# Local-attention layers on one Trainium2 core: a new order of every engine's steps, and the queries of a head pair held block-diagonally

### Which function is being tuned?

```python
def attn_layer(x, Wqkv, qs, ksc, Wo):          # x is shift_tokens(x) of the layer's input
    qkv = x @ Wqkv                             # 128 -> 3 * 1024
    q, k, v = split(qkv, 3, -1)                # 16 heads of 64
    q = l2norm(q) * qs; k = l2norm(k) * ksc
    q = q * cos * scale + rotate_half(q) * sin * scale
    k = k * cos / scale + rotate_half(k) * sin / scale
    out = local_attention(q, k, v)             # windows of 32 queries, 64 keys (own window and the one before)
    return out @ Wo

def ffn_layer(x, g, bln, W1, b1, W2, b2):
    xn = (x - mean(x)) / sqrt(var(x) + 1e-05) * g + bln
    a, gate = split(xn @ W1 + b1, 2, -1)       # 341 columns each
    return a * gelu(gate) @ W2 + b2

for i in range(6):
    x = attn_layer(shift_tokens(x), ...) + x
    x = ffn_layer(shift_tokens(x), ...) + x
```

### What does the change do?

Every engine's list of pieces in a step is put in a new order, with the tiles that the pieces belong to shifted (the weighing runs two tiles behind, VectorE's rotary work two ahead). On TensorE the projections, feed-forward products, output products and value products stand between transposes, scores and weighing. The queries of a head pair are stored block-diagonally (`qT` is zeroed once, and the two heads' rows go to separate columns), so a score product takes 128 rows against 64 stationary columns: 32 products a tile in place of 64. ScalarE writes each of the two query groups with two activations of 64 rows in place of one of 128. The values are shifted with 3 transfers a tile in place of 7. The first bank of the `up` products moves from the ring to `proj`. The loops below show the added lines only; the old order is in the listing above. ScalarE's loop is put in a new order in the same way and is left out here, and so are `output`, `mean`, `variance`, `spread`, `gate` and `gelu`, which only read or write other `proj` banks. `turns_of(0, k)` now waits for the square as well.

```diff
-    first = bad | ((np.arange(P)[:, None] < WINDOW) & (b < WINDOW))
+    first = bad | ((np.arange(P)[:, None] < 2 * WINDOW) & (b < WINDOW))
...
-LAST_STEP = NT + 5
+LAST_STEP = NT + 6
 
 
 def ring_order():
 
     out = []
     for g in range(-1, LAST_STEP + 1):
-        mine = [(f"T{i}", g) for i in (2,)]
-        if g % TILES == 3:
-            mine += [("up", (g - 7) // TILES)]
-        mine += [("V0", g), ("V1", g), ("T3", g), ("P0", g - 1), ("P1", g - 1), ("O0", g - 1), ("O1", g - 1),
-                 ("T0", g + 1), ("T1", g + 1)]
-        out += [(name, k) for name, k in mine if 0 <= k < (NSEQ if name == "up" else NT)]
+        mine = [("V0", g - 1), ("V1", g - 1), ("O0", g - 2), ("O1", g - 2), ("T0", g), ("T1", g), ("T2", g), ("T3", g),
+                ("P0", g - 1), ("P1", g - 1)]
+        out += [(name, k) for name, k in mine if 0 <= k < NT]
...
-        qT = sb("qT", [P, PAIRS, P])
+        qT = sb("qT", [P, PAIRS, 4, 2, WINDOW])
...
-                for dst, b, rows, src, s in ((64, 0, 64, own[0:64], 1), (0, 0, 64, own[64:P], 1),
-                                             (32, 1, 96, own[0:96], 0), (0, 1, 32, before[96:P], 0),
-                                             (0, 2, 64, own[32:96], 1), (96, 2, 32, own[0:32], 1),
-                                             (64, 2, 32, before[96:P], 1)):
-                    sp.dma_start(vmoved[dst:dst + rows, b, :, :], src[:, s, :, :]).then_inc(moved, 16)
+                for dst, rows, values in ((0, 32, before[96:P]), (32, 32, own[0:32]), (64, 64, own[32:96])):
+                    sp.dma_start(vmoved[dst:dst + rows, :, :, :], values).then_inc(moved, 16)
...
-                    mask = win_mask[k % TILES].rearrange("p (o k) -> p o k", o=1).broadcast_to([P, PAIRS, KEYS])
+                    mask = win_mask[s == 0 and k % TILES == 0].rearrange("p (o k) -> p o k", o=1).broadcast_to([P, PAIRS, KEYS])
...
-                    for b in range(2):
-                        for w in range(4):
-                            s = b ^ (w // 2)
-                            rows = slice(64 * b, 64 * b + 64)
-                            last = nc.tensor.matmul(
-                                scr[32 * w:32 * w + 32, s, p, :], qT[rows, p, 32 * w:32 * w + 32],
-                                kT[rows, p, j * P + 32 * w:j * P + 32 * w + KEYS],
-                                start=False, stop=True, skip_group_check=True)
+                    for w in range(4):
+                        s, odd = divmod(w, 2)
+                        last = nc.tensor.matmul(scr[64 * odd:64 * odd + 64, s, p, :], qT[:, p, w, :, :],
+                                                kT[:, p, j * P + 32 * w:j * P + 32 * w + KEYS],
+                                                start=False, stop=True, skip_group_check=True)
...
+            def weigh(k, half):
+
+                if half == 0:
+                    begin("O0", k)
+                    begin("O1", k)
+                    pe.wait_ge(ring_free, RING["P1", k] + 1)
+                    pe.wait_ge(moved, (k + 1) * 3 * 16)
                 banks = [ring_bank(f"O{i}", k)[:, :].rearrange("p (q k) -> p q k", q=PAIRS) for i in range(2)]
                 pe.sem_inc(pe_passed, 1)
                 last = [None, None]
-                for p in range(PAIRS):
+                for p in range(4 * half, 4 * half + 4):
                     for odd in range(2):
-                        for i in range(2):
-                            for s in range(2):
-                                b, w = s ^ i, 2 * i + odd
-                                m = (1 - odd) * 2 + b - 1
-                                v = vown[:, k % 2, 0, p, :] if m < 0 else vmoved[:, m, p, :]
-                                last[i] = nc.tensor.matmul(
-                                    banks[i][64 * b:64 * b + 64, p, 32 * odd:32 * odd + 32],
-                                    v[64 * s:64 * s + 64, :], pT[64 * s:64 * s + 64, p, 32 * w:32 * w + 32],
-                                    start=True, stop=True)
-                for i in range(2):
-                    last[i].then_inc(ring_full, 1)
+                        for s, b in ((0, 0), (1, 1), (0, 1), (1, 0)):
+                            rows = slice(64 * s, 64 * s + 64)
+                            v = vown[rows, k % 2, b, p, :] if odd else vmoved[rows, b, p, :]
+                            o = 64 * odd + 32 * b
+                            last[s] = nc.tensor.matmul(
+                                banks[s][64 * b:64 * b + 64, p, 32 * odd:32 * odd + 32],
+                                v, pT[rows, p, o:o + 32], start=True, stop=True)
+                if half:
+                    for i in range(2):
+                        last[i].then_inc(ring_full, 1)
...
             for g in STEPS:
                 j = g % TILES
                 up, rest = seq_at(g, 7), seq_at(g, 8)
+                if rest is not None:
+                    proj_emptied(1, g)
+                    feed_up(proj_bank(1, 1), 1).then_inc(gelu_full, 1)
+                if tile(g - 1):
+                    values(g - 1, 0)
+                    values(g - 1, 1)
+                if tile(g + 1):
+                    if j == 0 and rest is not None:
+                        pe.wait_ge(gelu_done, 3 * rest + 1)
+                    if j == 0 and seq_at(g, 4) is not None:
+                        pe.wait_ge(attn_added, 2 * seq_at(g, 4) + 1)
+                    if j == 1 and seq_at(g, 9) is not None:
+                        pe.wait_ge(gated, 3 * seq_at(g, 9) + 2)
+                    if j == 2 and seq_at(g, 6) is not None:
+                        pe.wait_ge(attn_added, 2 * seq_at(g, 6) + 2)
+                    if j == 3 and up is not None:
+                        pe.wait_ge(var_read, up + 1)
+                    project(0, g + 1)
+                if rest is not None:
+                    pe.wait_ge(gelu_done, 3 * rest + 2)
+                    feed_up(proj_bank(1, 1), 3).then_inc(lin_full, 1)
+                    feed_up(proj_bank(1, 0), 2).then_inc(gelu_full, 1)
+                if seq_at(g, 10) is not None:
+                    feed_down(seq_at(g, 10), g)
+                if tile(g - 2):
+                    weigh(g - 2, 0)
+                    weigh(g - 2, 1)
+                if tile(g + 1):
+                    if rest is not None:
+                        pe.wait_ge(gelu_done, 3 * rest + 3)
+                        pe.wait_ge(gated, 3 * rest + 1)
+                    if j == 1 and seq_at(g, 9) is not None:
+                        pe.wait_ge(gated, 3 * seq_at(g, 9) + 3)
+                    if j == 2 and seq_at(g, 10) is not None:
+                        pe.wait_ge(ffn_read, seq_at(g, 10) + 1)
+                    project(1, g + 1)
+                if rest is not None:
+                    proj_emptied(0, g + 1)
+                    feed_up(proj_bank(0, 1), 4).then_inc(lin_full, 1)
+                if tile(g):
+                    transpose_qk(g, 0)
+                if seq_at(g, 6) is not None:
+                    mean(seq_at(g, 6), g)
+                if seq_at(g, 3) is not None:
+                    output(seq_at(g, 3), 0, g)
+                if tile(g):
+                    transpose_qk(g, 1)
+                if up is not None:
+                    spread(up, g)
                 if tile(g):
                     mask_scores(g)
+                if seq_at(g, 5) is not None:
+                    output(seq_at(g, 5), 1, g)
+                if tile(g):
                     transpose_qk(g, 2)
+                    transpose_qk(g, 3)
+                    score(g, 0)
+                if rest is not None:
+                    pe.wait_ge(gated, 3 * rest + 1)
+                    proj_emptied(1, g + 1)
+                    feed_up(proj_bank(1, 1), 5).then_inc(lin_full, 1)
+                if tile(g - 1):
+                    transpose_probs(g - 1, 0)
+                if seq_at(g, 6) is not None:
+                    variance(seq_at(g, 6), g)
                 if up is not None:
                     pe.wait_ge(w1_in, 16 * (up // BATCH + 1))
                     pe.wait_ge(h_done, up + 1)
+                    feed_up(proj_bank(0, 0), 0).then_inc(gelu_full, 1)
                 if tile(g - 1):
                     transpose_probs(g - 1, 1)
                 if tile(g):
                     score(g, 1)
...
-                dst = (qT[:, 4 * half:4 * half + 4, :], kT[:, 4 * half:4 * half + 4, WINDOW + j * P:WINDOW + (j + 1) * P])[c]
-                empty(f"T{i}", k, dst, by_pair(f"T{i}", k, 4))
+                if c:
+                    empty(f"T{i}", k, kT[:, 4 * half:4 * half + 4, WINDOW + j * P:WINDOW + (j + 1) * P], by_pair(f"T{i}", k, 4))
+                else:
+                    act.wait_ge(ring_full, RING[f"T{i}", k] + 1)
+                    for b in range(2):
+                        rows = slice(64 * b, 64 * b + 64)
+                        last = nc.scalar.activation(
+                            qT[rows, 4 * half:4 * half + 4, :, b, :],
```

(122 more changed lines are left out.)

185 lines of the change are left out of this document (37 added, 148 removed).

### What does the profiler show before the change?

One profiled execution on the slowest core, in us unless ns is written; L12 is line 12 of the kernel. 1 busy time (PEld: TensorE's weight loads), 2 busy tenths in 40 slices (PEclk: granted clock), 3 DMA queues, 4 the chain that ended last, 5 costly groups with the idle time before them and its releaser, 6 DMA issues. The chain is left out here.

```text
span 4178.8 us, 148629 instructions
## 1 busy us (share of the span) xinstructions
PE 3768.3 (90%) x64802; PEld 2825.4 (68%) x64802; DVE 3340.3 (80%) x5087; ACT 2441.2 (58%) x4014; POOL 2317.9 (55%) x1367
## 2 busy tenths in 40 slices
PE   6888889589999999999999999899999999999996
PEld 4555555367777777777777777677777777777774
DVE  4445444388999988898998998889989999898983
ACT  3555555355666665656665665566666666566653
POOL 1001000366677666676666676667666677666661
PEclk8889998799999999999999999999999999999998
DMA  1000000121221211112221121111122111111112
GB/s 52 3 4 3 4 6 4 43 53 48 57 53 50 61 51 52 50 52 55 57 55 52 52 57 52 46 49 52 50 61 58 53 50 50 53 53 48 48 48 64
DMA packets 123003, 188.86 MB, mean 45 GB/s; under 512 B 25054, under 2 KB 44278, under 8 KB 122108
## 3 DMA queue, kind: packets, MB, share of 16 engines
q1 hardware_dynamic: 122364, 179.36, 15.9%
HBM read 24.08 MB, written 4.19 MB: 7 GB/s over the span
## 5 line engine op out<-in xcount | busy, mean ns | idle before, releaser
L1304 POOL TENSOR_TENSOR rc<-rc,rnorm 128x1024 f32<-128x1024 f32 x384 | 734.5, 1933 | 358.1 <-DVE rnorm L175 358.1
L1298 POOL TENSOR_TENSOR rc<-rc,rs 128x1024 f32<-128x1024 f32 x384 | 905.2, 2370 | 31.8 <-DVE rs L1366 28.0
L1326 POOL TENSOR_TENSOR prob_b<-prob_b,rinv 128x1024 f32<-128x1024 f32 x192 | 365.9, 1906 | 645.6 <-DVE rinv L1439 645.6
L1360 DVE TENSOR_TENSOR rc<-proj,rope_b 128x1024 f32<-128x1024 f32 x384 | 468.9, 1221 | 121.4 <-PE proj L906 73.2
L994 PE MATMUL ring<-pT,vmoved 64*64 64x32 f32 x18432 | 436.9, 221 | 106.8 <-issue 105.5
L1146 ACT ACTIVATE oT_b<-ring 128x512 f32<-128x512 f32 x384 | 209.3, 595 | 549.7 <-PE ring L994 549.7
L727 DVE TENSOR_REDUCE negmax<-tm 128x1 f32<-128x384 f32 (+3 forms) x512 | 247.7, 489 | 352.8 <-PE tm L419 343.6
L994 PEld LDWEIGHTS ring<-pT,vmoved 64*64 64x64 f32 x18432 | 401.9, 135 | 175.9 <-issue 158.2
L943 PEld LDWEIGHTS ring<-ident,rc 128*128 128x128 f32 x3072 | 361.2, 143 | 230.2 <-POOL rc L1304 72.6
L943 PE MATMUL ring<-ident,rc 128*128 128x128 f32 x3072 | 453.2, 277 | 59.0 <-POOL rc L1304 57.2
L1374 DVE TENSOR_REDUCE sums<-squares 128x16 f32<-128x1024 f32 x384 | 459.5, 1197 | 38.8 <-ACT squares L1158 38.0
(11 more groups left out here) (174 smaller groups left out, 8571.9 us busy)
## 6 DMA issues: line engine op xcount, KB each, us to landing
vmoved<-vown SPq DMA_DIRECT2D x576, 128.0 KB, 2.4
vmoved<-vown SPq DMA_DIRECT2D x192, 192.0 KB, 2.5
vmoved<-vown SPq DMA_DIRECT2D x576, 64.0 KB, 2.1
wqkv_raw<-in_L_ffn_Wqkv SPq DMA_DIRECT2D x40, 192.0 KB, 2.6
wo<-in_L_ffn_Wo SPq DMA_DIRECT2D x6, 512.0 KB, 4.4
x_attended<-xtok SPq DMA_DIRECT2D x8, 256.0 KB, 2.0
xtok_c<-x_attended SPq DMA_DIRECT2D x8, 256.0 KB, 4.5
out<-xtok_c SPq DMA_DIRECT2D x8, 256.0 KB, 2.5
```

The costliest lines, as they stand in the source:

```text
L1298: nc.gpsimd.tensor_tensor(rc[:, k % 2, c, :], rc[:, k % 2, c, :], rs[:, c, :], ALU.add).then_inc(add_done, 1)
L1304: nc.gpsimd.tensor_tensor(dst, dst, rnorm[:, k % 2, c * HEADS:(c + 1) * HEADS].rearrange("p (h o) -> p h o", o=1).broadcast_to([P, HEADS, ...
L1326: nc.gpsimd.tensor_tensor(pr, pr, rinv[:, :, :].rearrange("p q (s o) -> p q s o", o=1).broadcast_to([P, PAIRS, 2, KEYS]), ALU.mult).then_i ...
L1360: nc.vector.tensor_tensor(rc[:, k % 2, c, :].rearrange("p (h d) -> p h d", h=HEADS), proj[c][:, :].rearrange("p (h d) -> p h d", h=HEADS), ...
```

### How fast was the old version?

| | before |
|---|---|
| median of 3 runs | 4195.8 us (4185.53 to 4209.83) |
| the profiled execution's own time | 4180.53 us |
| its span in the trace | 4178.8 us |
| PE busy / PEld busy | 3768.3 us (90%) / 2825.4 us (68%) |
| DVE busy | 3340.3 us (80%) |
| ACT busy / POOL busy | 2441.2 us (58%) / 2317.9 us (55%) |
| matmul instructions | 64802 |
| mean granted TensorE clock | 0.959 of full speed |

### What happened to the run time?

Faster: a run takes 3.4% less time than it did.

The changed kernel takes 4049.2 us (median of 4 runs, 4046.8 to 4050.3) beside 4190.7 us for the kernel before in the same rounds: a ratio of 0.9658, with a 95% interval of 0.9618 to 0.9698. That is about 141 us less. The forecast was 4025 us in a range of 3940 to 4120 us.

What follows compares the result with a forecast made beforehand. TensorE was taken as the limit, VectorE close behind: a tile costs TensorE's busy 15.8 us in place of 16.7 us, so 0.9 us x 192 tiles = 173 us less, a few microseconds back: 4025 us, range 3940 to 4120.

Steps and rivals of the forecast that it cites:

- TensorE's stops: On TensorE, mostly stops of about 1.4 us within the weighing after many small products: idle time of 0.91 us a tile goes.
- The score products: On TensorE, 32 larger products, two side by side, cost about as much as 64 small ones (0.86 us as eight blocks).
- The double query copies: On ScalarE, the split query copies add about 1.2 us a tile, which its 37% of idle time holds.
- VectorE's relief: At VectorE's clamp, GpSimd now waits: up to 1.7 us a tile back, not on the path by itself.
- The way to a slower kernel: Waits on the two-bank ring and feed-forward gates cost 1.2 us a tile, giving 4250 us; slower had a chance of 0.08.

### Why was the prediction right in its result and wrong in two of its steps?

**The main cause.** The kernel became 3.4% faster because the new order of the engines' steps does two things at once: it ends TensorE's stops within its runs of small products, and it moves GpSimd's second addition of the rotated halves away from VectorE's short instructions for the root, which had been held until that addition ended. With the new order but the old score products the kernel took 3907.1 us, a ratio of 0.939. With the same new order and only that addition put back it took 4241.9 us, a ratio of 1.014, though the stops stayed away; and with that addition put back in the changed kernel it took 4163.8 us, a ratio of 1.000. That the stops had to go as well follows from a bound and not from a run: in the old order TensorE's busy time and stops filled 16.9 of 17.24 us a tile. The block-diagonal queries then gave part of the gain back: 0.966 with them against 0.939 without, which is 2.8% of the time.

**TensorE's stops: right.** The prediction took TensorE's idle time in the layers, 0.91 us a tile, as what the change would remove. Measured over 172 tiles, it fell from 1.11 to 0.21 us a tile, 0.91 us, and the stops in the weighing from 0.73 to 0.05 us. That the two figures are equal is chance in part: the prediction took all the idle time of a shorter stretch, and over the longer one there was more of it, of which some stayed. The reason given, hundreds of small products in a row, fits the traces: those stops lie multiples of about 125.5 matmul instructions apart, which with their weight loads are close to a 16 KB block of 256 instructions, and 129 of 135 follow the start of a fetch of such a block by under 2.2 us. But the order was not the only cure: with the block-diagonal part alone, in the old order, the stops were down to 0.04 us a tile.

**The score products: a term put at nothing.** The prediction said that 32 larger products, two side by side, would cost about as much as 64 small ones. They went from 1.72 to 2.17 us a tile, 0.45 us or 87 us over 192 tiles. It had scaled from a product of 256 columns at 226 ns: a quarter of the columns, two at a time, gives 28 ns an instruction or 1.8 us a tile; 33.9 ns were measured. Splitting the products again in the same layout left 2.08 us, so the size of a product is not the reason. The likeliest one is the number of places on the array that work at the same time, eight before and two (or four, when split) after; no run varied that number alone. The double query copies were said to fit into ScalarE's idle time. They did by its busy share (68% of the span), and TensorE's weight loads for the transposes, which need a bank emptied by them, waited for these copies for 62.5 us in a stretch of 2900 us, against 14.4 us without the double copies; but little of it reached TensorE's products, 0.11 us a tile of idle time ahead of the transposes against less than 0.01 us.

**VectorE's relief: about right in size, wrong in its place.** The prediction gave back up to 1.7 us a tile to VectorE, and 1.34 us were measured (15.53 to 14.19 us busy). But it called this "not on the path by itself" and gave it no term of its own. It is a condition of the whole gain. With the addition moved back in the changed kernel, VectorE was busy for 16.27 of 17.24 us a tile and the ratio was 1.000. The step that failed was to read VectorE's limit off its busy time alone, 15.3 us a tile: 0.4 us of short gaps between dependent instructions belong to it, and the time in which its small instructions are held is not fixed: the short instructions of the clamp and the root that took over 0.4 us each made 2.2 us a tile before, and 3.2 us in the changed kernel with the addition moved back. GpSimd still waited for the root before it scaled the queries there, in every tile, so the addition cost time through VectorE and not by making GpSimd late.

**Why the sum still came out.** The forecast of 173 us less stood against 141 us measured, and that is luck in part. The scores took 87 us of it back, which was missed, and terms that nobody had counted made up for some of that: about 0.16 us a tile, 31 us, went elsewhere (0.23 us if the stops among the old scores are counted as idle time alone). TensorE's clock was at its lower level for 95 us in 172 tiles before and for none after, which wasn't in the sum either. Its products took about twice as long there (426 ns in place of 216 ns for an output product), so by an estimate this is worth up to 0.27 us a tile, enough for all of it; no run separated it. By the tile this makes 117 us in 192 tiles. The rest of the 141 us lies outside the steady tiles (about 15 us, not looked into) and in the profiled execution of the kernel before, which was 10 us faster than that kernel's median.

**The way to a slower kernel,** waits on the ring of two banks and on the gates, did not come: TensorE's idle time ahead of the transposes fell from 0.22 to 0.11 us a tile, and all its idle time together was 0.21 us, where 1.2 us had been named as the price.

**What stays open.** The relief alone, in the old order, was measured only together with later keys (4253.8 us, 1.7% slower), so how much of the gain each of the two conditions would give by itself can't be told beyond the bound of 0.3 us a tile for the relief. The end of the stops in the old order was measured only together with the dearer score products (4200.6 us, a ratio of 1.009). That the fetch of instructions makes the stops rests on their times, not on a run that changed a fetch.

### What carries over to other kernels?

When two engines are within some per cent of each other, a change that relieves one can be worth nothing until the other is relieved too, as it was here, so both have to be priced with their short gaps and holds. Long runs of small products are worth breaking up with wide ones: that alone took the stops here from 0.73 to 0.14 us a tile. Halving the number of small score products by filling with zeros, together with fewer transfers, ended the stops too, but it cost 0.45 us a tile of score time. Look at the mean time of tiny instructions: one of 32 columns at 1.9 us beside neighbours of 0.2 us is a hold, and what GpSimd runs at that moment is the cause to test.

### What did the runs show of the hardware that was not expected?

- A run of small fp32 products at 13 to 15 ns an instruction stopped at multiples of about 125.5 matmul instructions, for 0.95 us a stop, and went on 2.43 us after the start of a 16 KB packet of instructions.
- A small VectorE instruction on SBUF, of any of the three forms tried (tensor_scalar, tensor_tensor, scalar_tensor_tensor), was held until 36 to 54 ns after the end of a GpSimd instruction; the held one took up to 2.4 us, against 0.19 us with GpSimd idle. Reductions of 1024 columns were not held: 1208 ns beside GpSimd and 1207 ns mostly without it.
- Score products of 64 streamed columns took 12.6 ns an instruction in eight places of the array (64 rows by 32 queries), 16.2 ns in four places (the same size), and 33.9 ns in two (128 rows by 64 queries).
